# Adding the causal mask on VectorE, in the pass that takes the maximum, instead of on TensorE

## The chip, the core and the metric

The kernel runs on one core of one Trainium2 chip. The metric is the device time of one execution in microseconds (us); the time before is the median of 3 runs. The engines are TensorE (PE in the profile, its weight loads PEld), VectorE (DVE), ScalarE (ACT), GpSimd (POOL) and SyncE (SP), which here only issues transfers. TensorE writes PSUM, 8 banks of 128 partitions by 512 fp32 values; VectorE and ScalarE read PSUM and read and write SBUF.

## The reference

One transformer block on x of shape (1, 4096, 256), with 16 heads of width 16 and a feed-forward width of 1024:

```python
def block(x):
    x = x + layernorm(attention(layernorm(x)))      # causal, 16 heads
    x = x + layernorm(relu(layernorm(x) @ W1 + b1) @ W2 + b2)

def attention(x):
    q, k, v = (heads(x @ W + b) for W, b in ((Wq, bq), (Wk, bk), (Wv, bv)))
    scores = q @ k.T / 4                             # 4096 x 4096 for each head
    scores = where(tril, scores, -1e5)
    return (softmax(scores) @ v) @ Wo + bo
```

## The kernel before

There are three phases. Phase 1 normalises x, projects Q, K and V chunk by chunk (8 chunks of 512 rows) and sends split Q and K through DRAM, from where they come back stacked by head. Phase 2 is the attention. Phase 3 does the output projection and the feed-forward part, again by chunks.

Phase 2 works on units (p, c): a pair p of heads (8 pairs) and a chunk c of 512 query rows (8 chunks), 64 units. The chunks run upwards for even pairs and downwards for odd ones, so that two units of chunk 0, and two of chunk 7, stand next to each other. A unit has two jobs. For the softmax it needs each row's maximum first, and this is the part that the change touches: TensorE computes scores with the query rows on the partitions, VectorE takes the maximum along the keys, and the negated maximum goes (split by GpSimd, turned by TensorE, copied by ScalarE, sent by SP's transfer `qs<-shift`) into two extra rows of the Q stack. Then the scores are computed again with the keys on the partitions, with the maximum already subtracted by those extra rows; ScalarE takes the exponential, GpSimd zeroes the upper triangle of the diagonal blocks, and TensorE multiplies with V.

The work of the first job comes in entries (u, t, b): 128 query rows (t, four in a chunk) against one block b of 512 keys, for both heads of the pair. A unit of chunk c has 4(c+1) entries. Those with b = c are diagonal: only the first (t+1)*128 keys are computed, and the last 128 of these hold a triangle of future keys. There are 1152 entries, 256 of them diagonal, 64 for each t. The work of the second job comes in 1152 steps of 128 keys.

An entry takes one of two ring slots, each two PSUM banks, one for a head. `score_max` writes the scores of each head (L798 in the profile). For a diagonal entry `hide_future` (L789) then adds the triangle of -1e30 to the last 128 columns: two small bf16 matrix products for each head, four for the entry, with an identity and the triangle stored in halves (`ident_rows`, `future_rows`), which SP copies into that form at the start with 8 transfers (L371). VectorE's `row_max` (L1053) takes the maximum of both heads in one TENSOR_REDUCE over up to 128x1024 values, and its count `ring_read` frees the slot. PE waits for this count before it writes the entry after next (`free_entry`).

The order on each queue is fixed by one loop over the steps. In each step PE issues the products with V of two steps earlier (`values`, L851), the two score products of the step (`score_exp`, L778), the entry or entries that the planned table `entries_at` puts there (mostly one), and now and then the transposes of a unit's sums (`turn_sums`, L831) and of its maxima (`turn_shift`, L822). 20 entries stand before the first step, and in the first units slightly more than one entry is planned for a step, until the entries are far enough ahead; near the end the table has fewer than one. ScalarE's exponentials are L617 and its copy of the sums L623; VectorE also takes the unit's negated maximum (L1061) and adds up the sums (L1072).

At the start GpSimd makes the constants one after another (L441 to L459), the last of them large memsets of `ks` and `vh`; SP waits for all of them before it goes on to phase 1's loop.

Of the kernel before, what the change touches and what calls it, by code (L numbers as in the profile page):

```python
# [21 lines left out]
def sandwich_block_kernel(nc, x, Wq, bq, Wk, bk, Wv, bv, Wo, bo, W1, b1, W2, b2, out):  # L22
# [3 lines left out]
    P = 128  # L26
# [4 lines left out]
    SCALE = float(HD) ** -0.5  # L31
    EPS = 1e-5
    NEG = -1e30
    CH = 512
    C = S // CH
    T = S // P
# [5 lines left out]
    PROD = 3 * HD  # L42
    AUG = PROD + 2
    HALF_P = P // 2
# [18 lines left out]
    for s, (u, j) in enumerate(STEPS):  # L63
        step_of.setdefault(u, s)
    last_entry = {u: e for e, (u, t, b) in enumerate(ENTRIES)}
    last_quad = {u: q for q, (u, jq) in enumerate(QUADS)}


# [80 lines left out]
    with ctx:  # L149
        def sb(name, shape, dt=fp32, life=ctx):  # L150
            return life.enter_context(nc.sbuf_tensor(name, shape, dt))

        def sem(name):
            return ctx.enter_context(nc.semaphore(name))


        identf = sb("identf", [P, P])
        ident_rows = sb("ident_rows", [P, 2, P], bf16)
        future_rows = sb("future_rows", [P, 2, P], bf16)
        eps_t = sb("eps_t", [P, 1])  # L160
        bq_t = sb("bq_t", [P, KD])
        bqs_t = sb("bqs_t", [P, KD])
# [41 lines left out]
        with ExitStack() as attention:  # L204
            ks, qs = [], []
            for b in range(2):
                ks.append(sb(f"ks{b}", [P, S], fp32r, attention))
                qs.append(sb(f"qs{b}", [P, S], fp32r, attention))
            vh = sb("vh", [P, T, H, HD + 1], life=attention)
            identb = sb("identb", [P, P], bf16, attention)  # L210
            causal_neg = sb("causal_neg", [P, P], bf16, attention)


        SPLITS = 2 * KD
# [20 lines left out]


        const_ready = sem("const_ready")
        rows_in = sem("rows_in")
        w_in = sem("w_in")
        w3_in = sem("w3_in")  # L240
        x_in = [sem(f"x_in{b}") for b in range(2)]
# [94 lines left out]
        x_v = x.rearrange("o (t p) d -> p (o t) d", p=P)  # L336
        out_v = out.rearrange("o (t p) d -> p (o t) d", p=P)

        FIRST_CONSTS, CONSTS = 3, 12
        LOADS = 6  # L340
        LOADS3 = 6
        LN1_LINKS = 2
# [9 lines left out]
        @block.sync  # L352
        def _(sp):
            def load_x(c, b):
                sp.dma_start(x1[:, b], tiles(x_v, c)).then_inc(x_in[b], 16)

            def store_parts(c):
                for n in range(SPLITS):

                    sp.wait_ge(qk_low, SPLITS + c * SPLITS + n + 1)  # L360
                    dst = scratch[n // KD, :, (n % KD) * P:(n % KD + 1) * P, bass.ds(c * CH, CH)]
                    sp.dma_start(f32(dst.rearrange("s p n -> p s n")), f32(parts[:, n])).then_inc(parts_stored[n], 16)

            load_x(0, 0)
            load_x(1, 1)

            sp.wait_ge(const_ready, CONSTS)
            for dst, src in ((ident_rows, identb), (future_rows, causal_neg)):
                for at in range(2):
                    for rows in range(2):  # L370
                        sp.dma_start(dst[at * HALF_P:(at + 1) * HALF_P, rows, :],  # L371
                                     src[rows * HALF_P:(rows + 1) * HALF_P, :]).then_inc(rows_in, 16)
            with sp.Fori(0, C // 2 - 1) as it:
                for b in range(2):

                    sp.wait_ge(xn_ready, it * 2 + b + 1)
                    load_x(it * 2 + b + 2, b)
                    store_parts(it * 2 + b)

            def load_stack(p, loaded, first=0, end=C):  # L380

                b, cols = p % 2, slice(first * CH, end * CH)
                for h in range(2):
                    rows = slice((2 * p + h) * HD, (2 * p + h + 1) * HD)
                    row = h * HALF_P
                    sp.dma_start(f32(qs[b][row:row + HD, cols]), f32(scratch[0, 0, rows, cols])).then_inc(loaded, 16)
                    sp.dma_start(f32(qs[b][row + HD:row + PROD, cols]), f32(scratch[0, :, rows, cols])).then_inc(loaded, 16)
                    sp.dma_start(f32(ks[b][row:row + 2 * HD, cols]), f32(scratch[1, :, rows, cols])).then_inc(loaded, 16)
                    sp.dma_start(f32(ks[b][row + 2 * HD:row + PROD, cols]), f32(scratch[1, 0, rows, cols])).then_inc(loaded, 16)

            def send_shift(u):

                p, c = UNITS[u]
                sp.wait_ge(score_read, shift_slot[u] + 1)
                for s in range(2):
                    for h in range(2):
                        row = h * HALF_P + PROD + s
                        dst = qs[p % 2][row:row + 1, c * CH:(c + 1) * CH].rearrange("s (t n) -> s t n", t=TC)
                        src = shift[(2 * s + h) * TC:(2 * s + h + 1) * TC, u % 2, :]
                        sp.dma_start(f32(dst), f32(src)).then_inc(shift_in[u % 2], 16)  # L400


            for first, end in ((0, C - 2), (C - 2, C)):
                for c in range(max(first, C - 2), end):
                    store_parts(c)

                for n in range(SPLITS):
                    sp.wait_ge(parts_stored[n], 16 + end * 16)
                load_stack(0, stack_in[0] if first else first_stack_in, first, end)
            load_stack(1, stack_in[1])  # L410
            for s in range(-PROLOGUE, NS + TAIL):
                if s in shift_at:
                    send_shift(shift_at[s])
                p = UNITS[STEPS[s][0]][0] if 0 <= s < NS else 0
                if p and p + 1 < NP and (s - step_of[p * C] - 2) % 8 == 0 and s < step_of[p * C] + 8 * C:
                    at = (s - step_of[p * C]) // 8
                    sp.wait_ge(score_read, exp_slot[step_of[p * C]])
                    load_stack(p + 1, stack_in[(p + 1) % 2], at, at + 1)


            with sp.Fori(0, C) as c:
                sp.wait_ge(out_ready, c + 1)
                sp.dma_start(tiles(out_v, c), y2[:, :, :]).then_inc(out_stored, 16)
            sp.wait_ge(out_stored, 16 + C * 16)
            for b in range(2):
                sp.wait_ge(shift_in[b], NU // 2 * 64)
                sp.wait_ge(stack_in[b], (1 + (NP // 2 - 1) * C) * STACK_DMAS * 16)
# [3 lines left out]
        def _(pool):  # L431
# [3 lines left out]
            def constant(ins):  # L435

                made[0] += 1
                ins.then_inc(const_ready, 1)
                pool.wait_ge(const_ready, made[0])
# [3 lines left out]
            def identity(m):  # L443
# [3 lines left out]

            identity(identf)
            assert made[0] == FIRST_CONSTS
            identity(identb)  # L450
            constant(g.memset(causal_neg[:, :], 0.0))

            constant(g.affine_select(out=causal_neg[:, :], in_=causal_neg[:, :], compare_op=ALU.is_ge, fill=NEG,
                                     base=0, pattern=[[-1, P]], channel_multiplier=1))
            for b in range(2):
                for h in range(2):
# [241 lines left out]
        def _(pe):  # L698
# [82 lines left out]
            def max_bank(e, h):  # L781
                return bank(2 * (entry_slot[e] % RING_SLOTS) + h)

            def hide_future(e, h):

                u, t, b = ENTRIES[e]
                at, row = t * P, h * HALF_P
                for rows in range(2):
                    last = mm(max_bank(e, h)[:, at:at + P], ident_rows[row:row + HALF_P, rows, :],  # L789
                              future_rows[row:row + HALF_P, rows, :], start=False, stop=(rows == 1))  # L790
                last.then_inc(ring_filled, 1)

            def score_max(e, h):

                u, t, b = ENTRIES[e]
                p, c = UNITS[u]
                i, cols, row = c * TC + t, max_cols(c, t, b), h * HALF_P
                last = mm(max_bank(e, h)[:, 0:cols], qs[p % 2][row:row + PROD, i * P:(i + 1) * P],  # L798
                          ks[p % 2][row:row + PROD, b * CH:b * CH + cols], start=True, stop=(b < c))
                if b < c:  # L800
                    last.then_inc(ring_filled, 1)
                else:
                    hide_future(e, h)

            def free_entry(e):

# [51 lines left out]
            pe.wait_ge(qk_low, SPLITS + C * SPLITS)  # L858
            pe.wait_ge(xT_copied, KD * C)
            pe.wait_ge(first_stack_in, STACK_DMAS * 16)  # L860
            pe.wait_ge(rows_in, 8 * 16)
            for s in range(-PROLOGUE, NS + TAIL):
                if s == 0:
                    pe.wait_ge(v_evacuated, 2 + 2 * C)
# [111 lines left out]
        def _(dve):  # L976
# [67 lines left out]
            def row_max(e):  # L1044

                u, t, b = ENTRIES[e]
                c, r = UNITS[u][1], entry_slot[e]
                at, cols = 2 * (r % RING_SLOTS), max_cols(c, t, b)
                if t == 0 and b == 0 and u > 1:

                    dve.wait_ge(negm_ready, u - 1)
                dve.wait_ge(ring_filled, ring_fills[r])
                v.tensor_reduce(mx[:, u % 2, :, t, b], ps[:, at:at + 2, 0:cols], axis=AX.X,  # L1053
                                op=ALU.max).then_inc(ring_read, 1)

# [116 lines left out]
```

## Time and profile before

| | us |
|---|---|
| median of 3 runs | 1990.52 (1988.29 to 1992.61) |
| the profiled execution | 1983.52 |
| its span, first to last instruction | 1981.8 |
| PE busy | 1801.2 (91% of the span) |
| DVE busy | 1563.3 (79%) |
| ACT busy | 1352.1 (68%) |
| POOL busy | 310.4 (16%) |

Busy shares are averages over the three phases. Phase 2's first step starts at about 195 us, and its last entry is read at about 1709 us. A matrix product's end is modelled in this profile, so that PE can show as busy while it is waiting in part; the start-to-start distance of equal products is the better measure.

### The profile page before, as it was taken

Reading aid. Unit: us, or ns where it says so; the run is one execution under the profiler, and the core shown is the slowest. Engines: PE = TensorE matmul, PEld = TensorE weight load, DVE = VectorE, ACT = ScalarE, POOL = GpSimd, SP = SyncE. Lnnn points to the kernel's source line nnn. Section 1 sums busy time; section 2 is a strip of 40 time slices with the busy share of each in tenths; the row PEclk is TensorE's granted clock in tenths of the full one; section 3 lists DMA queues with packets and bytes.
Section 4 is the critical chain, followed back from the end, with each engine's and each line's share of the span. In section 5 each row is a group of like instructions: output and inputs, shape, how many; then the busy total and the mean of one; then the engine's idle time right before and its main releaser. Section 6 shows DMA issues by size and latency. Waiting matters only on the chain.

```text
span 1981.8 us, 41600 instructions
## 1 busy us (share of the span) xinstructions
PE 1801.2 (91%) x16576; PEld 862.0 (43%) x16576; DVE 1563.3 (79%) x1891; ACT 1352.1 (68%) x2702; POOL 310.4 (16%) x631
## 2 busy tenths in 40 slices
PE   5930999999999999999999999999999999879997
PEld 5810333333433333334433333443333333468886
DVE  6640899998888999987899998878998676367764
ACT  3310677888777888887778888877887788634542
POOL 4200310000121000001210000112000001124533
PEclk9955999999999999999999999999999899989999
DMA  6741000010001001100010001001100200000000
GB/s 218 240 116 52 2 1 2 2 40 27 2 9 42 18 2 23 28 18 2 26 30 13 2 25 41 2 2 33 34 2 18 70 1 2 2 1 21 21 21 22
DMA packets 42119, 61.19 MB, mean 31 GB/s; under 512 B 7960, under 2 KB 23704, under 8 KB 41560
## 3 DMA queue, kind: packets, MB, share of 16 engines
q1 hardware_dynamic: 33304, 51.01, 8.5%
q10 hardware_dynamic: 8640, 7.74, 1.2%
q8 instruction: 123, 2.02, 0.4%
q14 instruction: 52, 0.43, 0.1%
HBM read 37.10 MB, written 20.97 MB: 29 GB/s over the span
## 4 chain that ended last, share of the span: by engine, by line
PE 76%; DVE 8%; ACT 6%; DMA 5%; SPq 3%; issue 2%; ACTq 0%; POOL 0%; DVEq 0%
PE ps L851 28%; PE ps L778 22%; PE ps L798 11%; DVE mx L1053 4%; ACT prob L617 4%; PE ps L915 3%; PE ps L933 3%; DMA qs<-shift 3%; PE ps L831 2%; DMA qk_parts<-parts 2%; PE ps L789 2%; ACT acc_s L623 2%; PE ps L718 1%; PE ps L901 1%; SPq L400 1%
## 5 line engine op out<-in xcount | busy, mean ns | idle before, releaser
L1053 DVE TENSOR_REDUCE mx<-ps 128x2 f32<-128x1024 f32 (+3 forms) x1152 | 1287.6, 1136 | 246.0 <-PE ps L798 151.5
L617 ACT ACTIVATE prob<-ps 128x512 f32<-128x512 f32 (+3 forms) x2304 | 1168.0, 561 | 376.5 <-PE ps L778 343.2
L851 PE MATMUL ps<-prob,vh 128*17 128x256 f32 x8704 | 683.3, 380 | 13.3 <-ACT acc_s L623 13.0
L778 PE MATMUL ps<-qs,ks 50*128 50x512 f32 (+3 forms) x2304 | 609.4, 477 | 71.4 <-DMA qs<-shift 49.1
L798 PE MATMUL ps<-ks,qs 48*128 48x512 f32 (+3 forms) x2304 | 497.0, 394 | 37.9 <-DVE parts L1009 30.6
L778 PEld LDWEIGHTS ps<-qs,ks 50*128 50x128 f32 x2304 | 247.8, 184 | 567.9 <-ACT prob L617 458.8
L851 PEld LDWEIGHTS ps<-prob,vh 128*17 128x17 f32 x8704 | 144.4, 95 | 320.1 <-ACT prob L617 165.5
L798 PEld LDWEIGHTS ps<-ks,qs 48*128 48x128 f32 x2304 | 241.9, 189 | 53.2 <-issue 31.0
L505 POOL TENSOR_SCALAR_AFFINE_SELECT prob<-prob 128x256 f32<-128x256 f32 x256 | 104.1, 406 | 557.8 <-ACT prob L617 556.5
L533 POOL TENSOR_TENSOR h_lo<-h_raw,h_hi 128x512 fp32r<-128x512 f32 x64 | 91.7, 1442 | 131.1 <-ACT h_hi L668 129.5
L485 POOL CAST negm_hi<-negm 128x8 fp32r<-128x8 f32 x64 | 12.1, 190 | 516.1 <-ACT prob L617 337.5
L512 POOL TENSOR_TENSOR attn_sb<-osum,rden 128x128 f32<-128x128 f32 x64 | 25.7, 402 | 380.8 <-DVE rden L1075 380.8
L789 PE MATMUL ps<-future_rows,ident_rows 64*128 64x128 bf16 x1024 | 81.8, 227 | 0.0
L661 ACT ACTIVATE std<-mv,eps_t 128x4 f32<-128x4 f32 x24 | 7.1, 296 | 89.0 <-DVE mv L985 89.0
L933 PE MATMUL ps<-w_hi,h_hi 128*128 128x256 f32 x256 | 63.7, 287 | 0.0
L933 PE MATMUL ps<-w_lo,h_hi 128*128 128x256 f32 x256 | 62.6, 282 | 0.0
L667 ACT ACTIVATE h_raw<-ps,b_t 128x512 f32<-128x512 f32 x64 | 44.1, 689 | 22.8 <-PE ps L915 19.3
L831 PE MATMUL ps<-identf,acc_s 128*128 128x128 f32 x256 | 41.7, 286 | 12.1 <-DVE mx L1053 10.2
L789 PEld LDWEIGHTS ps<-future_rows,ident_rows 64*128 64x128 bf16 x1024 | 34.2, 98 | 41.5 <-issue 34.1
L933 PEld LDWEIGHTS ps<-w_lo,h_hi 128*128 128x128 f32 x256 | 49.0, 191 | 0.1
L933 PEld LDWEIGHTS ps<-w_hi,h_hi 128*128 128x128 f32 x256 | 48.9, 191 | 0.1
L915 PE MATMUL ps<-xn2T_hi,w_hi 128*128 128x512 f32 x128 | 43.3, 419 | 3.0 <-ACT h_hi L668 1.5
(97 smaller groups left out, 1095.1 us busy)
## 6 DMA issues: line engine op xcount, KB each, us to landing
qk_parts<-parts SPq DMA_DIRECT2D x32, 512.0 KB, 4.3
qs<-qk_parts SPq DMA_DIRECT2D x98, 64.0 KB
ks<-qk_parts SPq DMA_DIRECT2D x98, 64.0 KB
x<-in_L_attn_x SPq DMA_DIRECT2D x8, 512.0 KB, 5.9
qs<-shift SPq DMA_DIRECT2D x256, 2.0 KB
x_sb<-in_L_attn_x ACTq DMA_DIRECT2D x8, 512.0 KB, 7.7
out_dram<-y SPq DMA_DIRECT2D x8, 512.0 KB, 2.9
qs<-qk_parts SPq DMA_DIRECT2D x96, 32.0 KB
```

The costliest lines, as they stand in the source:

```text
L505: g.affine_select(out=block, in_=block, compare_op=ALU.is_ge, fill=0.0, base=0, pattern=[[0, 2], [1, P]], channel_multiplier=-1).then_inc( ...
L533: g.tensor_tensor(h_lo[:, f, :], h_raw[:, f % H_RAW, :], f32(h_hi[:, f, :]), ALU.subtract).then_inc(h_low, 1)
L617: nc.scalar.activation(prob[:, s // 2 % QUADS_IN_RING, h, s % 2, col:CH], bank(EXP_BANK + n % EXP_BANKS)[:, col:CH], ACT.Exp).then_inc(sco ...
L667: nc.scalar.activation(h_raw[:, f % H_RAW, :], bank(4 + f % 2), ACT.Relu, bias=b1_t[:, f:f + 1])
L778: mm(bank(EXP_BANK + n % EXP_BANKS)[:, col:CH], ks[p % 2][row:row + AUG, j * P:(j + 1) * P], qs[p % 2][row:row + AUG, c * CH + col:(c + 1) ...
L789: last = mm(max_bank(e, h)[:, at:at + P], ident_rows[row:row + HALF_P, rows, :], future_rows[row:row + HALF_P, rows, :], start=False, stop ...
L798: last = mm(max_bank(e, h)[:, 0:cols], qs[p % 2][row:row + PROD, i * P:(i + 1) * P], ks[p % 2][row:row + PROD, b * CH:b * CH + cols], star ...
L831: last = tr(bank(2 * (r % RING_SLOTS))[:, t * P:(t + 1) * P], acc_s[:, u % 2, t * P:(t + 1) * P], identf[:, :])
L851: last = mm(bank(ACC_BANK)[group:group + HD + 1, first:end], vh[:, 2 * jq + k, 2 * p + h, :], prob[:, q % QUADS_IN_RING, h, k, first:end], ...
L915: last = mm(bank(4 + f % 2), a[:, k, f * P:(f + 1) * P], b[:, k, :], start=(n == 0), stop=(n == len(passes) - 1))
L933: last = mm(bank(6 + h)[:, (t % 2) * D:(t % 2 + 1) * D], a[:, f, t * P:(t + 1) * P], b[:, f, :], start=(n == 0), stop=(n == len(passes) - 1))
L1053: v.tensor_reduce(mx[:, u % 2, :, t, b], ps[:, at:at + 2, 0:cols], axis=AX.X, op=ALU.max).then_inc(ring_read, 1)
```

## The change

Diagonal entries lose the four small products. On VectorE a diagonal entry is no longer one TENSOR_REDUCE for both heads but one `tensor_tensor_reduce` for each head: it adds a bf16 mask from SBUF (`future`, 512 columns, zero but for the triangle in the last 128) to the scores in PSUM, writes the sums as bf16 into a scratch tile `masked` that nothing reads, and keeps the maximum in `mx`. Other entries are as before.

```diff
-            identb = sb("identb", [P, P], bf16, attention)
-            causal_neg = sb("causal_neg", [P, P], bf16, attention)
+            future = sb("future", [P, CH], bf16, attention)
+            masked = sb("masked", [P, 2, 2, CH], bf16, attention)
...
-        FIRST_CONSTS, CONSTS = 3, 12
+        FIRST_CONSTS, CONSTS = 3, 10
...
             sp.wait_ge(const_ready, CONSTS)
-            for dst, src in ((ident_rows, identb), (future_rows, causal_neg)):
-                for at in range(2):
-                    for rows in range(2):
-                        sp.dma_start(dst[at * HALF_P:(at + 1) * HALF_P, rows, :],
-                                     src[rows * HALF_P:(rows + 1) * HALF_P, :]).then_inc(rows_in, 16)
...
-            identity(identb)
-            constant(g.memset(causal_neg[:, :], 0.0))
+            constant(g.memset(future[:, :], 0.0))
-            constant(g.affine_select(out=causal_neg[:, :], in_=causal_neg[:, :], ...
+            constant(g.affine_select(out=future[:, CH - P:CH], in_=future[:, CH - P:CH], ...
...
-            def hide_future(e, h):
-                u, t, b = ENTRIES[e]
-                at, row = t * P, h * HALF_P
-                for rows in range(2):
-                    last = mm(max_bank(e, h)[:, at:at + P], ident_rows[row:row + HALF_P, rows, :],
-                              future_rows[row:row + HALF_P, rows, :], start=False, stop=(rows == 1))
-                last.then_inc(ring_filled, 1)
...
-                          ks[p % 2][row:row + PROD, b * CH:b * CH + cols], start=True, stop=(b < c))
-                if b < c:
-                    last.then_inc(ring_filled, 1)
-                else:
-                    hide_future(e, h)
+                          ks[p % 2][row:row + PROD, b * CH:b * CH + cols], start=True, stop=True)
+                last.then_inc(ring_filled, 1)
...
-            pe.wait_ge(rows_in, 8 * 16)
...
                 dve.wait_ge(ring_filled, ring_fills[r])
+                if b == c:
+                    if u or t > 1:
+                        dve.wait_ge(ring_read, entry_slot[diag_entry[4 * u + t - 2]] + 1)
+                    for h in range(2):
+                        last = v.tensor_tensor_reduce(masked[:, t % 2, h, 0:cols], ps[:, at + h, 0:cols], future[:, CH - cols:CH],
+                                                      1.0, LOWEST, ALU.add, ALU.max, mx[:, u % 2, h, t, b:b + 1])
+                    last.then_inc(ring_read, 1)
+                    return
```

## Rows read from the trace of the kernel before

**Rows 1.** Busy time by stretch (PE, PEld, DVE, ACT, POOL; x instructions; clock; DMA).
```profile
200.00:350.00 150.00, 141.82 (x1331) 55.81 (x1331) 137.66 (x140) 107.11 (x217) 23.02 (x51) 0.98 0.01 2
500.00:600.00 100.00, 96.36 (x992) 40.76 (x984) 82.36 (x95) 75.31 (x165) 18.23 (x60) 1.00 0.02 6
200.00:1710.00 1510.00, 1459.87 (x14437) 578.06 (x14437) 1307.01 (x1313) 1186.80 (x2400) 166.93 (x507) 0.99 0.06 17
```
**Rows 2.** The same view for line 789 alone (PE, PEld).
```profile
200.00:350.00 150.00, 6.21 (x80) 2.62 (x80) 0.98 0.01 2
500.00:600.00 100.00, 9.30 (x120) 3.87 (x120) 1.00 0.02 6
860.00:1000.00 140.00, 11.28 (x144) 4.69 (x144) 1.00 0.04 11
1230.00:1360.00 130.00, 11.01 (x144) 4.56 (x144) 1.00 0.04 10
200.00:1710.00 1510.00, 76.36 (x976) 31.93 (x976) 0.99 0.06 17
```
**Rows 3.** Chain of waits from 205 to 1710 us, shares by line.
```profile
by line: PE ps L851 36.7%; PE ps L778 29.2%; PE ps L798 13.7%; DVE mx L1053 5.4%; ACT prob L617 4.6%; PE ps L831 2.5%; PE ps L789 2.0%; ACT acc_s L623 1.9%; issue 1.1%; DMA qs<-shift 1.0%; PE ps L822 0.8%; SPq L400 0.7%; ACTq L349 0.5%; ACT
```
**Rows 4.** Chain of waits from 250 to 330 us, shares and its longest piece.
```profile
by line: DVE mx L1053 30.9%; PE ps L851 22.1%; PE ps L778 18.7%; PE ps L798 11.9%; ACT prob L617 4.8%; issue 2.5%; PE ps L831 2.4%; DMA qs<-shift 2.0%; SPq L400 1.7%; ACT acc_s L623 1.2%; PE ps L789 1.1%; PE ps L822 0.5%; ACT shift L631 0.2
...
269.50 6.91 DVE mx L1053 x6
```
**Rows 5.** Timeline of PE, steps around 425 us: start, length, instruction.
```profile
420.70 0.63 PE L851 MATMUL ps<-prob,vh 128*17 128x256 f32 x8
...
424.42 0.63 PE L851 MATMUL ps<-prob,vh 128*17 128x256 f32 x8
...
425.55 0.30 PE L789 MATMUL ps<-future_rows,ident_rows 64*128 64x128 bf16 x4
425.78 0.63 PE L851 MATMUL ps<-prob,vh 128*17 128x256 f32 x8
...
427.00 0.63 PE L851 MATMUL ps<-prob,vh 128*17 128x256 f32 x8
```
**Rows 6.** Timeline of ACT at 420 us; in brackets the idle time before.
```profile
420.64 2.24 ACT L617 ACTIVATE prob<-ps 128x512 f32<-128x512 f32 x4 [0.22 <-PE ps L778]
```
**Rows 7.** Groups of instructions, shapes apart: busy us, mean ns, idle before and releaser.
```profile
L1053 DVE TENSOR_REDUCE mx<-ps 128x2 f32<-128x1024 f32 x960 | 1158.5, 1224 | 169.7 <-PE ps L798 151.5 <-PE ps L789 11.1
...
L1053 DVE TENSOR_REDUCE mx<-ps 128x2 f32<-128x256 f32 x64 | 27.0, 423 | 5.8 <-PE ps L789 5.1
...
L985 DVE BATCH_NORM_AGGREGATE mv<-st 128x2 f32<-128x6 f32 x128 | 12.2, 158 | 3.3
L1009 DVE SCALAR_TENSOR_TENSOR parts<-ps,bqs_t,parts 128x512 fp32r<-128x512 f32 x16 | 11.4, 747 | 34.1 <-ACT parts L577 34.1
```
**Rows 8.** Timeline at 127 us, DVE.
```profile
127.15 1.28 DVE L1015 TENSOR_TENSOR vh<-ps,bv_b 128x512 f32<-128x512 f32 x2
```
**Rows 9.** Timeline of the first 30 us: POOL, DVE and SP.
```profile
1.76 0.20 POOL L444 MEMSET identb<- 128x128 bf16 x1
...
2.46 0.20 POOL L451 MEMSET causal_neg<- 128x128 bf16 x1
...
3.16 14.26 POOL L458 MEMSET ks<- 32x4096 f32 x4
...
9.76 8.90 DVE L989 TENSOR_SCALAR xn<-x,mv,rstd 128x256 f32<-128x256 f32 x4
...
18.54 2.48 SPq L371 DMA_DIRECT2D ident_rows<-identb  x4
...
25.67 1.39 DVE L989 TENSOR_SCALAR xn<-x,mv,rstd 128x256 f32<-128x256 f32 x4
```
**Rows 10.** Chain of waits up to 215 us, the piece before phase 2's first step.
```profile
157.03 37.95 DMA qs<-shift
```
**Rows 11.** Waits by total: us, times, longest.
```profile
PEld ps L778 <- ACT prob L617: 458.8, 1051, 6.2
```

More of the change, by code:

```diff
@@ L33, in sandwich_block_kernel @@
     NEG = -1e30
+    LOWEST = -3e38
     CH = 512
@@ L65, in sandwich_block_kernel @@
     last_entry = {u: e for e, (u, t, b) in enumerate(ENTRIES)}
+    diag_entry = [e for e, (u, t, b) in enumerate(ENTRIES) if b == UNITS[u][1]]
     last_quad = {u: q for q, (u, jq) in enumerate(QUADS)}
@@ L157, in sandwich_block_kernel @@
         identf = sb("identf", [P, P])
-        ident_rows = sb("ident_rows", [P, 2, P], bf16)
-        future_rows = sb("future_rows", [P, 2, P], bf16)
         eps_t = sb("eps_t", [P, 1])
@@ L237, in sandwich_block_kernel @@
         const_ready = sem("const_ready")
-        rows_in = sem("rows_in")
         w_in = sem("w_in")
@@ L449, in _ @@
             assert made[0] == FIRST_CONSTS
-            identity(identb)
-            constant(g.memset(causal_neg[:, :], 0.0))
-            constant(g.affine_select(out=causal_neg[:, :], in_=causal_neg[:, :], compare_op=ALU.is_ge, fill=NEG,
+            constant(g.memset(future[:, :], 0.0))
+            constant(g.affine_select(out=future[:, CH - P:CH], in_=future[:, CH - P:CH], compare_op=ALU.is_ge, fill=NEG,
                                      base=0, pattern=[[-1, P]], channel_multiplier=1))
```

## The prediction

> **What bounds the kernel now.** I read the busy time by stretch first, to find the stage that the change touches, then the chain of waits in that stage, then the timelines of PE and ACT in a few steps. From 200 to 1710 us PE is busy for 1460 of 1510 us, DVE for 1307 and ACT for 1187 [rows 1]. A busy PE is not yet the bound, so the chain has to say: PE's own lines hold most of it (L851 36.7%, L778 29.2%, L798 13.7%), DVE's maxima 5.4%, ACT's exponentials 4.6%, and the four small products of the mask, L789, 2.0% [rows 3]. The timelines agree. Three plain steps from 420.70 to 424.42 us take 1.24 us each [rows 5]; ACT does its four exponentials of two such steps in 2.24 us and then waits 0.22 us for PE [rows 6]. So PE paces a plain step, ACT would pace it at some 1.12 us, and DVE comes between: where it is behind, it takes six entries in 6.91 us, 1.15 each [rows 4].
>
> Two stretches differ. From 200 to 350 us, where slightly more than one entry is planned for a step, DVE is busy for 137.7 of 150 us [rows 1] and holds 30.9% of the chain of 250 to 330 us [rows 4]. From 500 to 600 us, around the two neighbouring units of chunk 0, 120 of the 976 products stand in 100 us, DVE is busy for only 82.4 and PE for 96.4 [rows 1, 2]. There are three such stretches with 30, 36 and 36 diagonal entries, 102 of the 244 that come after 200 us (120, 144, 144 and 976 products by four) [rows 2]. That is what speaks for the change: the entries on which DVE gets more work are dense where DVE has the most room.
>
> **PE loses four products for an entry.** The step with them runs from 424.42 to 425.78, 1.36 us, against 1.24 for the plain ones, so 0.12 us [rows 5]. The chain gives the same: 2.0% of 1505 us is 30 us, 0.12 for each of 244 [rows 2, 3]; of the 76.4 us of L789's own busy time [rows 2] the rest lies over other products. 244 x 0.12 = 29 us, if nothing else is late in their place. The other 12 entries stand in the prologue, behind which PE waits 38 us for a transfer [rows 10]; they save nothing, and a few us more of DVE there are hidden by the same wait.
>
> **VectorE's price.** Before, an entry is one reduce, 423 ns for 128 columns of each head and 1224 for 512 [rows 7]: 1.043 ns a column over both heads, 157 ns fixed, and a mean of 0.824 us over the four sizes. After, it is two passes of 128 to 512 columns, 320 on average, with a second operand. The trace has no such instruction. At one column per 1.043 ns the columns cost what they did, 0.668 us for both passes, and all depends on what a pass costs beside. From below: plain additions of 512 columns out of PSUM pass in 1.28 us for two, 0.64 each, 0.106 beside the columns; an entry then costs 0.88, +0.06. From above: a pass like the two-operation instruction on PSUM with an SBUF operand, 747 ns for 512, with the shortest DVE instruction behind it, 158 ns, to hand over the maximum [rows 7, 8]; 0.905 less 0.534 is 0.371 beside the columns, an entry costs 1.41, +0.59. I take the nearest row, that two-operation instruction by itself: 0.213 beside the columns, an entry 1.09, **+0.27 us**.
>
> The Trainium skill, "VectorE: DVE Perf Modes", section "Two Vector instructions with no wait between them", treats an operation that also writes out its accumulator as two instructions, the main one and a read of the accumulator. No row of this trace has such a pair; by that rule the sum would be the upper end's below.
>
> What lies behind +0.27: 244 x 0.27 = 66 us more of DVE, 1373 busy in 1481 us of stage. Around chunk 0, 82.4 + 30 x 0.27 = 90.5 against PE's 100 - 30 x 0.12 = 96.4 [rows 1, 2]. It fits. What stands behind a late entry is the next reduce on DVE, and PE's entry after next. Two ring slots let one entry run about 0.7 us late before PE notices (two steps of 1.24 less a fill and a normal read of 1.22); the largest diagonal entry at 2 x 0.747 = 1.5 us is 0.3 over the plain one. I charge 2 us for places where several meet. In the first stretch DVE is the bound for about a third of the time: 80 products are 20 entries, of which a third lose both the 0.12 and the 0.27, 20/3 x 0.39 = 2.6 us [rows 2, 4]. The new wait before a diagonal entry is for DVE's own read two diagonal entries back, long done, and costs nothing; the unused sums go to a tile that nobody waits for.
>
> Contention with GpSimd is a cost that the trace shows elsewhere: four normalisations take 8.90 us beside POOL's memsets and 1.39 without them [rows 9]. POOL is busy for 18.2 of 100 us around chunk 0 [rows 1]. If a pass that meets it were held for one 0.4 us mask of the exponentials, 244 x 2 x 0.18 x 0.4 = 35 us more of DVE, 0.14 an entry, inside the bounds above. The skill's "GPSIMD Engine Reference", section "Specifications", puts such contention on VectorE's two-port modes and on two SBUF inputs; the new pass has one input in PSUM, and by that nothing is to be added.
>
> **The start.** POOL's second identity goes, 0.70 us from 1.76 to 2.46, and its triangle grows from 128 to 512 columns: `ks` shows 14.26 us for four of 4096, 0.87 ns a column, some 0.3 us more [rows 9]. DVE's normalisation ends behind those memsets, so phase 1 begins about 0.4 us sooner (between 0 and 0.7). SP's eight transfers, some 5.5 us of its queue from 18.54 us on, go too, and the third chunk of x is asked for that much sooner; the chain runs through PE there, so nothing is gained. The first wait of phase 2 is a transfer [rows 10] that may give back the 0.4 or not. I count 0.4.
>
> **Sum.** -29 + 2 + 2.6 - 0.4 = -25 us from the profiled execution's 1983.5, that is 1958.7. It lies 7 us below the median of the timed runs, against which the result is read: 1990.5 - 25 = **1966 us**, -1.2%.
>
> **Rivals.** (a) A pass costs its upper end, +0.59. Around chunk 0 DVE needs 82.4 + 30 x 0.59 = 100.1 us where PE needs 96.4: these stretches stay as they are, and their 102 x 0.12 = 12 us are not won; the first stretch loses 20/3 x 0.71 = 4.7. -17 + 4.7 - 0.4 = -13, 1978 us. For it: nothing in the trace shows the new instruction cheaper; against: the two parts of my upper bound may overlap as the additions do.
>
> (b) Slower: VectorE becomes the bound around chunk 0 because the new pass takes two cycles where a reduce takes one, say 2.09 ns a column. An entry costs 2 x (0.668 + 0.213) = 1.76, +0.94; the three stretches need 82.4 + 28.2 = 110.6 for each 100, 3.4 x 10.6 = +36 us; the others keep -17, the first loses 7: +26, 2016 us. It decides from an added 0.70 us on, where 3.4 x (82.4 + 30 x 0.70 - 100) + 6.7 x 0.82 just eats the 17: 0.96 us for a 512-column pass. For it: two streams and a write where the reduce has one stream. Against: the two-operation instruction has these too, at 0.747 [rows 7].
>
> (c) No change: the freed time turns into PE's wait for ACT. Weight loads for the score products are released by ACT's exponentials 1051 times [rows 11], and the smallest diagonal entry's step falls to about 1.0 us, under ACT's 1.12. Then the step keeps its length where it was already near ACT's, and with DVE's added 0.27 the rest goes as well: 1988 us. Against: ACT holds 4.6% of the chain only [rows 3] and catches up 0.1 us in every plain step [rows 5, 6].
>
> **How the numbers follow.** The forecast has 0.57, from 1960 to 1973 by itself; (a) 0.15; (c) 0.11; (b) 0.14; 0.03 goes to a gain beyond the sum, which ends at -30 from the four products and -0.7 at the start. A measurement of this kernel tells 0.2%, 4 us, from no change. Faster takes the forecast, (a), and the rest: 0.75; same is (c), 0.11; slower is (b), 0.14. The range reaches from the full 31 us and a little, 1957, over (a) and (c) to 1992, leaving most of (b) out.
>
> **What would show it.** Right: L789 gone; PE's step at a diagonal entry as long as a plain one; L1053's share of the chain from 205 to 1710 us under 9%; two passes for an entry of about 0.75 us at 512 columns and 0.35 at 128; DVE's busy time in the stage near 1370 us; the granted clock as before, near 1.0 [rows 1]. Wrong: passes of 0.96 us or more at 512 columns, PE's L798 waiting for DVE around chunk 0, or a chain where ACT's share has grown by what L789 lost.

## The result and the profile after

The changed kernel takes 1981.88 us (median of 20 runs, 1976.62 to 2013.25) where the kernel before, in runs beside it, takes 1996.2 (20 runs). The ratio is 0.9931, 95% interval 0.9916 to 0.9946: 14 us faster, not 25. A second set of the same kernel gave 0.9962 (0.9934 to 0.999). The medians are over all runs; the ratios leave out a run more than 1.5% above the fastest of its kernel, here one of the 20. The changed kernel's first profiled execution has a span of 1987.5 us, 5.7 *longer* than that of before; why that is no contradiction is told below.

First the groups of instructions of the changed kernel on DVE (busy us, mean ns of one, idle before), to be held against [rows 7]:

```profile
L1043 DVE TENSOR_REDUCE mx<-ps 128x2 f32<-128x1024 f32 x896 | 1080.0, 1224 | 159.9 <-PE ps L783 155.2
L1039 DVE CUSTOM_DVE_ANT_0 masked<-ps,future 128x512 bf16<-128x512 f32 x128 | 83.3, 688 | 6.8 <-PE ps L783 6.2
...
L1039 DVE DVE_READ_ACCUMULATOR2_ANT mx<- 128x1 f32 x512 | 42.5, 83 | 0.0
...
L1039 DVE CUSTOM_DVE_ANT_0 masked<-ps,future 128x128 bf16<-128x128 f32 x128 | 31.7, 285 | 3.8 <-PE ps L783 3.2
```

A pass costs 688 ns for 512 columns and 285 for 128, and each has a read of the accumulator of 83 ns behind it, as the Trainium skill has it ("VectorE: DVE Perf Modes", section "Two Vector instructions with no wait between them"). How they overlap stands in the timeline of DVE of the changed kernel at a diagonal entry of 512 columns:

```profile
430.24 0.69 DVE L1039 CUSTOM_DVE_ANT_0 masked<-ps,future 128x512 bf16<-128x512 f32 x1
430.85 0.08 DVE L1039 DVE_READ_ACCUMULATOR2_ANT mx<- 128x1 f32 x1
430.85 0.69 DVE L1039 CUSTOM_DVE_ANT_0 masked<-ps,future 128x512 bf16<-128x512 f32 x1
...
```

The second pass starts 0.61 us after the first, together with the first's read: the read is hidden, and the entry takes 1.30 us to the end of its second pass where the reduce took 1.22. VectorE's part is all but free: DVE is busy for 1320 us in the stage (the row below), where 1370 was forecast.

Then the busy time by stretch and the chain of waits of the changed kernel, 200 or 205 to 1710 us, against [rows 1, 3]:

```profile
200.00:1710.00 1510.00, 1454.32 (x13447) 561.83 (x13451) 1320.02 (x2047) 1182.47 (x2397) 166.87 (x504) 0.98 0.06 17
```

```profile
by line: PE ps L833 36.6%; PE ps L772 29.8%; PE ps L783 13.9%; DVE mx L1043 5.1%; ACT prob L611 4.5%; PE ps L813 2.6%; ACT acc_s L617 1.8%; issue 1.6%; DMA qs<-shift 1.1%; PE ps L804 0.9%; DVE masked L1039 0.8%; SPq L395 0.8%; ACTq L348 0.4
```

(L833 are now the products with V, L772 the score products, L783 the entries, L611 the exponentials.) The small products are gone, DVE has 13 us more work in the stage, PE's lines still hold the chain, and no line has plainly taken the freed share (the score products' line has 29.8% after 29.2). That is the puzzle: these two views do not say where half of 29 us went. The steps themselves say it. PE and ACT of the kernel before, a diagonal entry of 128 columns and the step behind it:

```profile
809.87 0.63 PE L851 MATMUL ps<-prob,vh 128*17 128x256 f32 x8
...
810.82 0.29 PE L789 MATMUL ps<-future_rows,ident_rows 64*128 64x128 bf16 x4
...
811.04 0.63 PE L851 MATMUL ps<-prob,vh 128*17 128x256 f32 x8
811.60 0.57 PE L778 MATMUL ps<-qs,ks 50*128 50x512 f32 x2
...
812.33 0.63 PE L851 MATMUL ps<-prob,vh 128*17 128x256 f32 x8
```

and the same two steps of the changed kernel:

```profile
813.42 0.63 PE L833 MATMUL ps<-prob,vh 128*17 128x256 f32 x8
...
814.47 0.63 PE L833 MATMUL ps<-prob,vh 128*17 128x256 f32 x8
814.57 2.07 ACT L611 ACTIVATE prob<-ps 128x512 f32<-128x512 f32 x4 [0.48 <-PE ps L772]
815.02 0.69 PE L772 MATMUL ps<-qs,ks 50*128 50x512 f32 x2
...
815.88 0.63 PE L833 MATMUL ps<-prob,vh 128*17 128x256 f32 x8
...
816.44 0.50 PE L772 MATMUL ps<-qs,ks 50*128 50x512 f32 x2
...
817.03 1.08 ACT L611 ACTIVATE prob<-ps 128x512 f32<-128x512 f32 x2 [0.39 <-PE ps L772]
```

Before, the two steps take 1.17 + 1.29 = 2.46 us; after, 1.05 + 1.41 = 2.46. The diagonal step won its 0.12, the next one gave it back. The place: the two score products from 815.02 on take 0.69 us together where an undisturbed pair takes 0.50 (816.44), so the second, that of head 1, starts 0.2 us late, at 815.22. It may only write its bank, one of three, when the exponential of head 0 of the step before has read it, and that one runs from 814.57 to 815.17. ACT itself is no bottleneck there: it had waited 0.48 us for PE. It is a loop through both engines: from an exponential of head 0 over the other head's score product, an entry, the products with V and the next score product to the exponential of head 0 two steps later. (The products with V of a step are for steps three to five earlier, not two, so they wait for none of these exponentials.) The loop takes 2.46 us here, from 814.57 to 817.03, about as long as two plain steps, and PE had no slack beside it. Even before the change the pair at 811.60 takes 0.57 us: its second product was held a little, too.

For 512 columns the step of 1.36 is now one of 1.22 to 1.25, and most of the gain is kept. PE of the changed kernel, the step of such an entry:

```profile
428.88 0.63 PE L833 MATMUL ps<-prob,vh 128*17 128x256 f32 x8
...
430.11 0.63 PE L833 MATMUL ps<-prob,vh 128*17 128x256 f32 x8
```

How often a bank holds PE can be counted in the traces: of 986 score products of head 1 (steps 64 to 1049), 371 start 0.03 to 0.06 us behind the end of the exponential that frees their bank (held, for short) in the kernel before, and 443 in the changed one.

To sum this up over the attention I take a unit's length as the distance between two successive copies of sums on ACT (L623 before, L617 after). For the second unit of chunk 7 they are, first before, then after:

```profile
403.14 0.60 ACT L623 ACTIVATE acc_s<-ps 128x512 f32<-128x512 f32 x1
444.32 0.60 ACT L623 ACTIVATE acc_s<-ps 128x512 f32<-128x512 f32 x1
```

```profile
407.68 0.60 ACT L617 ACTIVATE acc_s<-ps 128x512 f32<-128x512 f32 x1
448.67 0.60 ACT L617 ACTIVATE acc_s<-ps 128x512 f32<-128x512 f32 x1
```

41.18 and 40.99 us, 0.19 less for four diagonal entries, where 4 x 0.12 = 0.48 was forecast. There are 16 kinds of units (chunk, up or down). The table has the mean of each kind over units 8 to 55 of 64, without units in which TensorE's clock was granted at half; the last column is the sum of the 16 against before, times four, for all 64 units.

```
                     up, c=4   down, c=4   down, c=2   down, c=7   sum of 16   64 units
before                 26.06       26.70       16.35       41.18      377.43
before, again          26.04       26.70       16.35       41.19      377.27       -1
after                  25.81       25.92       16.34       40.98      374.08      -13
after, again           25.81       25.89       16.33       40.94      373.75      -15
```

The gain per unit is 0.8 us at best and nothing at chunk 2 going down. At full clock the change is worth 13 to 15 us, as the timed 14 has it.

**Why the first profile was longer.** The granted clock of TensorE in the changed kernel's two profiles drops to half (1.2 GHz) inside the attention at places where that of before does not. The busy time by stretch of the changed kernel's first profile around two of them, the granted clock being the number behind the last bracket, 0.79 and 0.83:

```profile
195.00:260.00 65.00, 60.09 (x445) 24.28 (x445) 53.06 (x89) 38.91 (x83) 19.66 (x36) 0.79 0.01 2
560.00:580.00 20.00, 19.37 (x152) 7.59 (x153) 14.39 (x29) 13.19 (x30) 2.51 (x8) 0.83 0.01 2
```

and of the kernel before:

```profile
195.00:260.00 65.00, 60.68 (x542) 25.48 (x542) 57.52 (x60) 42.01 (x91) 20.42 (x38) 0.91 0.01 2
560.00:580.00 20.00, 18.90 (x185) 7.83 (x186) 16.39 (x18) 15.55 (x34) 2.68 (x9) 1.00 0.01 2
```

The first stretch comes from the 38 us without work before it [rows 10]: the clock is still at half when work returns, in this profile until 222 us, in that of before until 206; in the second profiles of the two it is until 205, so this differs from one execution to the next. The unit at 560 to 580 took 18.96 us where its kind takes 16.34. Four such drops (23.9 us at half between 230 and 1500 us), the late rise, and some more behind 1500 us make the first profile longer than it would be; the second profile of the same kernel has a span of 1977.4 us.

### The profile page after: what moved, and what is told of

Its sections match the earlier page's. It is cut to its first block, busy times and chain, and to the rows that moved or that the text cites. A ratio compares the mean times of both kernels' runs of the same rounds, so it can differ in the third digit from the quotient of the medians.

```text
span 1987.5 us, 40556 instructions
## 1 busy us (share of the span) xinstructions
PE 1801.8 (91%) x15552; PEld 849.8 (43%) x15552; DVE 1577.9 (79%) x2659; ACT 1349.4 (68%) x2702; POOL 309.7 (16%) x629
## 4 chain that ended last, share of the span: by engine, by line
PE 78%; DVE 7%; ACT 5%; DMA 5%; SPq 3%; issue 2%; ACTq 0%; POOL 0%; DVEq 0%
PE ps L833 28%; PE ps L772 23%; PE ps L783 11%; PE ps L896 4%; PE ps L914 4%; DVE mx L1043 4%; ACT prob L611 4%; DMA qs<-shift 3%; PE ps L813 2%; DMA qk_parts<-parts 2%; PE ps L712 2%; ACT acc_s L617 1%; PE ps L882 1%; SPq L395 1%; SPq L361 1%
## 5 line engine op out<-in xcount | busy, mean ns | idle before, releaser
L611 ACT ACTIVATE prob<-ps 128x512 f32<-128x512 f32 (+3 forms) x2304 | 1165.4, 561 | 382.5 <-PE ps L772 351.4
L1043 DVE TENSOR_REDUCE mx<-ps 128x2 f32<-128x1024 f32 x896 | 1080.0, 1224 | 159.9 <-PE ps L783 155.2
L833 PE MATMUL ps<-prob,vh 128*17 128x256 f32 x8704 | 692.1, 385 | 14.5 <-ACT acc_s L617 14.4
L772 PE MATMUL ps<-qs,ks 50*128 50x512 f32 (+3 forms) x2304 | 624.0, 482 | 73.4 <-DMA qs<-shift 49.2
L783 PE MATMUL ps<-ks,qs 48*128 48x512 f32 (+3 forms) x2304 | 508.8, 397 | 40.2 <-DVE parts L990 30.4
L772 PEld LDWEIGHTS ps<-qs,ks 50*128 50x128 f32 x2304 | 258.1, 186 | 582.3 <-ACT prob L611 438.3
L833 PEld LDWEIGHTS ps<-prob,vh 128*17 128x17 f32 x8704 | 144.8, 95 | 355.6 <-ACT prob L611 194.0
L1039 DVE CUSTOM_DVE_ANT_0 masked<-ps,future 128x128 bf16<-128x128 f32 (+3 forms) x512 | 229.9, 487 | 73.1 <-PE ps L783 71.2
L783 PEld LDWEIGHTS ps<-ks,qs 48*128 48x128 f32 x2304 | 249.9, 191 | 57.0 <-issue 30.8
L813 PEld LDWEIGHTS ps<-identf,acc_s 128*128 128x128 f32 x256 | 28.6, 148 | 38.3 <-issue 37.1
```

Source lines behind the costliest of these rows:

```text
L611: nc.scalar.activation(prob[:, s // 2 % QUADS_IN_RING, h, s % 2, col:CH], bank(EXP_BANK + n % EXP_BANKS)[:, col:CH], ACT.Exp).then_inc(sco ...
L772: mm(bank(EXP_BANK + n % EXP_BANKS)[:, col:CH], ks[p % 2][row:row + AUG, j * P:(j + 1) * P], qs[p % 2][row:row + AUG, c * CH + col:(c + 1) ...
L813: last = tr(bank(2 * (r % RING_SLOTS))[:, t * P:(t + 1) * P], acc_s[:, u % 2, t * P:(t + 1) * P], identf[:, :])
L833: last = mm(bank(ACC_BANK)[group:group + HD + 1, first:end], vh[:, 2 * jq + k, 2 * p + h, :], prob[:, q % QUADS_IN_RING, h, k, first:end], ...
L1039: last = v.tensor_tensor_reduce(masked[:, t % 2, h, 0:cols], ps[:, at + h, 0:cols], future[:, CH - cols:CH], 1.0, LOWEST, ALU.add, ALU.max ...
```

## The experiments

Each run stands against the kernel before on the same chip; what TensorE's clock does to the times is told at the end of this section. Three theories stood at first. L: the freed TensorE time turns into the wait for a score bank. D: VectorE's dearer diagonal entries eat it. K: the sum was right, and the clock takes half back.

**TensorE's part alone (e1).** The kernel before, without the small products (so the maximum is taken without the causal mask):

```diff
-                          ..., start=True, stop=(b < c))
-                if b < c:
-                    last.then_inc(ring_filled, 1)
-                else:
-                    hide_future(e, h)
+                          ..., start=True, stop=True)
+                last.then_inc(ring_filled, 1)
```

> The kernel before without the four small products; VectorE's pass is the old reduce, so the maximum is taken without the causal mask (left out here). TensorE's part of the change alone. Theory L (the freed TensorE time turns into a wait for one of the three score banks that ScalarE still reads): about the change's own gain, -12 to -16 us against before. Theory D (VectorE's dearer diagonal entries eat half of it): the whole -25 to -30 us. Theory K (the sum was right, but TensorE's clock falls more often once it has less to do): -12 to -16 us, and the profile shows more stretches under full clock than that of the kernel before; in stretches at full clock the units are 0.45 us shorter, where L expects 0.1 to 0.25.

Measured: 1975.1 us, ratio 0.9888 (0.9861 to 0.9915), 22 us faster. The time alone lies between the theories. The units do not: the sum of 16 is 373.89, -14 us for all, the same as the changed kernel's, and 445 of the 986 products are held. So at full clock removing VectorE's part gives hardly anything back, and D falls as the main cause. Between 230 and 1500 us its clock is at half for 17 us, which K had expected, but its units at full clock are not 0.45 us shorter, which K had expected too.

**VectorE's part alone (e2).** The kernel before with the small products *and* the new passes:

```diff
+                if b == c:
...
+                    for h in range(2):
+                        last = v.tensor_tensor_reduce(masked[:, t % 2, h, 0:cols], ps[:, at + h, 0:cols], ...)
+                    last.then_inc(ring_read, 1)
+                    return
```

> The kernel before, four small products kept, with VectorE's new pass for each head (the mask is added twice). VectorE's part alone. L: 0 to +3 us, since an entry's two passes cost hardly more than the one reduce. D: +10 to +16 us. K: 0 to +3 us.

Measured: 2000.5 us, ratio 1.0016 (0.9993 to 1.0039), +3 us and not clear of zero; its units are as before's (377.51 in 16). D, which had 10 to 16 us here, falls again.

**Another order of a step (e3, e4).** Changed kernel and kernel before, with the products with V and the entry between the two score products:

```diff
                 if scored:
                     score_exp(s, 0)
-                    score_exp(s, 1)
+                for half in halves(q) if 0 <= q < NQ else ():
+                    if values_step(q, half) == s:
+                        values(q, half)
                 for e in es:
...
+                if scored:
+                    score_exp(s, 1)
```

> The changed kernel with another order of TensorE's work in a step: the score product of the first head, the products with V, the entry, the score product of the second head, next to which stands the first of the next step. This takes the products with V and the entry out of the way from the end of one exponential to the start of the one two steps later. L: the wait for a bank goes, and the freed time is won: 1956 to 1970 where the changed kernel has 1982, or -28 to -40 us against before. D: no better than the changed kernel, -10 to -16. K: as D.

> The kernel before with the same new order, its mask still on TensorE. L: little to be won, 0 to -10 us, since TensorE's own work with the small products fills the step; the difference to the new order with the change is then 24 to 30 us, twice what it was in the old order. D and K: 0, and the difference stays at 14.

Measured: 1996.5 us (0.9992, 0.9967 to 1.0016) and 2025.4 us (1.0131, 1.0085 to 1.0177). Both forecasts missed. The difference between the two is 28 us by the ratios, as L had it, but e3 is slower than the changed kernel by time (in part by its clock, see below) and hardly faster by its units (373.45 in 16; 381.61 in e4), so the order did not do what it was made for. The trace of e3 shows a second wait in the place of the first: a step's score product of head 1 now comes last, its exponential is late by as much, and now the next step's product of head 0 is what waits for it. ACT and PE of e3 behind a diagonal entry:

```profile
813.35 2.18 ACT L611 ACTIVATE prob<-ps 128x512 f32<-128x512 f32 x4 [0.63 <-PE ps L772]
...
813.97 0.53 PE L772 MATMUL ps<-qs,ks 50*128 50x512 f32 x2
```

The first of the four exponentials ends 0.60 us after 813.35, at 813.95; the second product of the pair from 813.97 on, that of the next step's head 0, starts at 814.00, 0.05 us behind it. So the other head now meets such a wait. It is not the whole of it: products of head 0 start 0.03 to 0.06 us behind their bank's exponential 119 times of 986 in e3 and 89 in e4, and what else lengthened the steps of this order is not shown. An order had to be found in which both heads have slack.

**The entry between the score products (e5, e6).** Again the changed kernel and the kernel before:

```diff
                 if scored:
                     score_exp(s, 0)
+                for e in es[:1]:
+                    free_entry(e)
+                    score_max(e, 1)
+                    score_max(e, 0)
+                if scored:
                     score_exp(s, 1)
-                for e in es:
+                for e in es[1:]:
                     free_entry(e)
                     score_max(e, 0)
```

> The changed kernel with the entry's two products between the step's two score products (score of head 0, entry of head 1, entry of head 0, score of head 1, then the products with V of the next step), so that neighbours still lie in different halves of the array's rows. From the end of an exponential of head 0 to the start of the one two steps later there is then one entry less, 0.34 us, and the wait for a bank has room both ways. L: a short diagonal entry's step and the one behind it take 2.2 to 2.3 us together where the changed kernel has 2.46, and the freed time is won: 1962 to 1974 where the changed kernel has 1982. If the bank is not what gives the time back: 1978 to 1986.

> The kernel before with the same order. L: its steps are mostly full of TensorE's own work, so less is won than with the change, 0 to -12 us, and the difference to the same order with the change is 22 to 30 us. If the bank is not the cause: the difference stays at 14.

Measured: 1959.5 us, ratio 0.9827 (0.9788 to 0.9866), and 1988.25 us, ratio 0.9967 (0.9942 to 0.9991). These are L's forecasts, except that e5 is 2.5 us better than its range, and the difference is 28 to 29 us. PE of e5 at a diagonal entry of 128 columns:

```profile
800.72 0.63 PE L833 MATMUL ps<-prob,vh 128*17 128x256 f32 x8
...
801.28 0.32 PE L783 MATMUL ps<-ks,qs 48*128 48x128 f32 x1
...
801.81 0.63 PE L833 MATMUL ps<-prob,vh 128*17 128x256 f32 x8
...
803.04 0.63 PE L833 MATMUL ps<-prob,vh 128*17 128x256 f32 x8
```

1.09 + 1.23 = 2.32 us for the two steps where the kernel before and the changed one have 2.46 (forecast: 2.2 to 2.3). Of the 986 products of head 1, 74 are held now, where it was 443. In units, for the kinds shown before (e7 is told below):

```
                     up, c=4   down, c=4   down, c=2   down, c=7   sum of 16   64 units
e1, no mask            25.74       25.90       16.36       40.98      373.89      -14
e2, both masks         26.13       26.68       16.36       41.12      377.51        0
e5, after, between     25.53       25.32       15.80       40.04      367.96      -38
e6, before, between    25.88       26.54       15.95       40.90      374.80      -11
e7, no mask, between   25.45       25.34       15.83       40.02      367.59      -39
```

The step from e6 to e5 is the change itself, made where a bank seldom holds PE: 27 us in units, 28 to 29 in time. One caution: e6's small products overlap each other less in this order (together they are busy for 126.5 us, against 81.8 in the kernel before), so a part of these 27 us may be that.

**The same kernels once more.**

> The changed kernel once more, for a second profile and time. L: 14 us under before; the units at full clock as in its first profile, 3.3 us less in sixteen; where its clock falls differs from the first profile. K: again more stretches under full clock than a profile of the kernel before has, at the same places (570, 920, 1200, 1390 us).

> The kernel before once more, for a second profile. L: the units at full clock as in its first profile; it too has short stretches at half clock inside the attention in this profile or in its slower runs, so that its times spread over 20 us. K: none but those at the start and near 1540 us, as in its first profile.

Measured: 1985.3 us (0.9962, 0.9934 to 0.999) and 1990.6 us (0.9992, 0.9961 to 1.0024). The units repeat to 0.3 us in 16. The second profile of the changed kernel has 23.9 us at half clock between 230 and 1500 us again, at 622 and 912 us, and only the second is near a place of the first profile; that of before has none, though its times spread from 1984 to 2008.

**VectorE's price in the new order (e7, e5 again).** e7 is e1 with the order of e5.

> The kernel before in the order of the run with the entry between the score products, without the four small products and with the old reduce for both heads (no causal mask in the maximum). It shows whether VectorE's dearer diagonal entries cost anything once TensorE no longer waits for a bank. L (VectorE's part is hidden): within 4 us of the same order with the change, -32 to -40 us against before. D: 6 us or more under it.

> The changed kernel in the new order once more, on the same chip as the run without a mask. L: -30 to -40 us against before; units at full clock 9 us shorter in sixteen than before; few stretches at half clock inside the attention, since TensorE waits less for ScalarE than in the changed kernel.

Measured: 1954.3 us (0.9805, 0.9779 to 0.9831) and 1961.6 us (0.9821, 0.9788 to 0.9854). By the ratios against before the two are 3 us apart, inside both intervals (5 and 7 us each way); the medians, 7 us apart, would say more, and the units say 1 us. VectorE's part stays nearly hidden even now. e5 is the fastest kernel here that computes the masked maximum, 34 to 36 us under before in two sets.

**The clock in every run.** Each of these runs has its span and its mean granted clock on record, and as the clock is at one of two levels, 1.2 or 2.4 GHz, the two give its time at half clock. In the 73 such runs of the kernel before this time lies between 135 and 209 us, and a straight line through them has 0.33 us of device time for each us at half. With each run set by this to 160 us at half, an estimate from these runs, the runs of a kernel lie within 1 to 2 us (standard deviation), and the means are:

```
                      us    against before   units, from the tables
before               1993
after                1979        -15             -13, -15
e1, no mask          1976        -17             -14
e2, both masks       1996         +2               0
e3, after, order     1983        -11
e4, before, order    2014        +20
e5, after, between   1956        -37             -38
e6, before, between  1983        -10             -11
e7, no mask, between 1955        -38             -39
```

Both sets of the changed kernel come out at 1979. What the clock itself took is small: the median time at half clock is 166 and 179 us in its two sets and 164 in the three sets of before that stand beside later runs, which makes 1 and 5 us of time. So the second set's 8 us is 15 at equal clock, and K does not explain the missing half. VectorE's part costs about 2 us (e2 against before, the changed kernel against e1). At equal clock e3 is 11 us faster than the kernel before and 4 slower than the changed one.

## Why the prediction came out too large

**TensorE's term.** "244 x 0.12 = 29 us, if nothing else is late in their place" is the step that failed. The 0.12 was right: the 512-column step went from 1.36 to 1.23 us, and in e5's order the change is worth 27 to 29 us. Something *was* late in its place, most of all behind the smaller diagonal entries: the score bank that the exponential of the step before still holds. 13 to 15 us of the 29 were won. I had PE's wait for ACT as rival (c), with a chance of 0.11, but by ACT's pace of 1.12 us a step and at the price of the whole gain, and argued it away by averages: ACT holds 4.6% of the chain and catches up 0.1 us in every plain step. Both are true and beside the point. A loop of 2.46 us through two engines beside two plain steps of the same length leaves no slack, however idle ACT is. The view for it was at hand: the 0.22 us that ACT waits for PE in each pair [rows 6] I read as proof that PE sets the pace, when a loop through both engines can leave ACT idle in the same way. The sign that I named for (c), a grown share of ACT in the chain, did not come either (4.5% after 4.6%); the share that grew is the score products' own (29.2 to 29.8%).

**VectorE's term.** +0.27 us an entry was too dear. Over the whole run DVE's busy time rose from 1563.3 to 1577.9 us, 14.6 for 256 entries, +0.057, the lower bound: a pass of 512 columns follows the one before at 0.61 us, and the accumulator's read lies beside the next pass. GpSimd held none up: the 128 passes of 512 columns take 681 to 693 ns each. The rivals (a) and (b) fell with it, and so did most of the charges of 2 and 2.6 us for late entries: e2 has units as long as before's, is about 2 us longer in all at equal clock, and takes 166.2 us from the third to the eighth copy of sums, which begin in the first stretch, where before takes 165.7. These charges made the sum come nearer by luck: with VectorE's term at what it was, the forecast would have been some 3 us further off.

**The start.** 0.4 us forecast; the first copy of sums is at 207.93 us before and 208.29 after, and in the second profiles at 207.65 and 207.37. These differ by as much as the 0.4 itself, so whether it was won is not shown.

**The clock** was forecast as before. It was not, in either profile of the changed kernel. Drops to half between the clock's first rise (238 us at the latest) and 1500 us make up 23.9 us in each of these, 17 us in e1, which has TensorE's part alone, 6.8 in e6 and 10.2 in e7; in both profiles of before, in e2, in e3, e4 and the two of e5 there are none. A drop of 6.8 us costs about 2.6 (18.96 less 16.34). This is a second, smaller miss: by the mean clocks of the timed runs it took some 1 us of the gain in the first set and 5 in the second. The drops are longest in the three profiles that have the old order without the small products, but e6 and e7 have some too, and what causes them is not shown.

## What to carry to other kernels

Before counting what a removed instruction saves, follow the buffers of the *next* stage round: if a loop over two engines is as long as the steps that it spans, the engine that looks busy does not set the pace alone, and its freed time is given back one step later. Test it by pairs of steps, not by shares. And where a gain is given back so, look for an order in which the loop has slack before anything is made faster: here a few lines of order were worth 22 to 24 us on top of the change, more than the change itself, and 7 to 11 without it.

## What was not expected of the hardware

The pass that adds, reduces and writes out 512 columns, with the mask read from SBUF, takes 688 ns, about as long as a plain addition of the same size (0.68 each at 127 us before [rows 8]), and the accumulator's read of 83 ns costs no time of its own when another pass follows at once. How far small products overlap each other depends on the order around them: the same 1024 products are busy together for 81.8 us in one order and for 126.5 in another.
